# A five-stage decoder layer: every loop of the program written out, with constant waits and addresses

**Profile.** How to read it: one execution, slowest core, us unless ns; L and a number is a source line. 1 busy time by engine, 2 the same in 40 slices (tenths; PEclk the granted TensorE clock), 3 DMA queues, 4 the chain that set the end, 5 groups by cost and what they waited for, 6 DMA issues and landing times. The chain is left out here.

```text
span 3263.3 us, 66181 instructions
## 1 busy us (share of the span) xinstructions
PE 3033.4 (93%) x20536; PEld 2260.4 (69%) x20536; DVE 2375.7 (73%) x5371; ACT 2092.9 (64%) x3974; POOL 476.0 (15%) x388
## 2 busy tenths in 40 slices
PE   7999999789997996999999999999999999999677
PEld 6887888566665785776776767777767677777445
DVE  6444442389998434888888888888888888888678
ACT  2111110389998102998898889888888898899222
POOL 1210220000000001121121112211111121110320
PEclk9999999899999998999999999999999999999887
DMA  5443433699998787112121212121212121210502
GB/s 178 140 133 119 129 120 94 170 217 221 219 222 230 215 253 191 33 47 53 37 62 45 55 35 64 47 53 38 61 45 55 34 65 42 58 46 14 152 0 103
DMA packets 334051, 334.06 MB, mean 102 GB/s; under 512 B 17680, under 2 KB 251856, under 8 KB 333392
## 3 DMA queue, kind: packets, MB, share of 16 engines
q1 hardware_dynamic: 333776, 330.40, 37.7%
HBM read 229.67 MB, written 100.66 MB: 101 GB/s over the span
## 5 line engine op out<-in xcount | busy, mean ns | idle before, releaser
L1135 PE MATMUL d_T<-d_ident,d_prob 128*128 128x128 f32 x6144 | 854.0, 276 | 0.8 <-ACT d_PT L1229 0.8
L1218 ACT ACTIVATE d_prob<-d_prob,d_nmax 128x1608 f32<-128x1608 f32 x512 | 835.9, 1633 | 18.6 <-DVE d_nmax L1283 18.6
L1135 PEld LDWEIGHTS d_T<-d_ident,d_prob 128*128 128x128 f32 x6144 | 744.8, 143 | 56.2 <-ACT d_PT L1235 3.2
L1229 ACT ACTIVATE d_PT<-d_T 128x512 f32<-128x512 f32 x1024 | 597.1, 594 | 219.3 <-PE d_T L1135 217.0
L1283 DVE CUSTOM_DVE_ANT_0 d_prob<-d_SC,cross_mask 128x804 f32<-128x804 f32 x512 | 509.7, 996 | 273.1 <-PE d_SC L1118 259.9
L1118 PE MATMUL d_SC<-cross_K,d_Q 128*128 128x402 f32 x2048 | 649.2, 398 | 59.3 <-issue 42.8
L1283 DVE CUSTOM_DVE_ANT_0 d_prob<-d_SC,cross_mask,d_nmax 128x804 f32<-128x804 f32 x512 | 535.9, 1047 | 1.6 <-PE d_SC L1118 0.8
L1118 PEld LDWEIGHTS d_SC<-cross_K,d_Q 128*128 128x128 f32 x2048 | 312.3, 192 | 305.6 <-issue 188.3
L1157 PE MATMUL d_O<-d_PT,d_V 128*32 128x512 f32 x3072 | 411.3, 608 | 0.3 <-ACT d_PT L1235 0.3
L649 ACT ACTIVATE b_prob<-b_prob,b_nmax 128x128 f32<-128x128 f32 (+3 forms) x512 | 283.6, 555 | 132.6 <-DVE b_nmax L704 132.0
L1294 DVE COPY d_PT<-d_T 128x512 f32<-128x512 f32 x512 | 351.3, 686 | 8.6 <-PE d_T L1135 8.6
(11 more groups left out here) (177 smaller groups left out, 3981.5 us busy)
## 6 DMA issues: line engine op xcount, KB each, us to landing
cross_kraw<-in_ctxT SPq DMA_DIRECT2D x128, 201.0 KB, 3.8
a_wraw<-in_wqkvT SPq DMA_DIRECT2D x48, 512.0 KB, 6.1
qk_hi<-a_st_hi SPq DMA_DIRECT2D x64, 256.0 KB, 2.4
qk_lo<-a_st_lo SPq DMA_DIRECT2D x64, 256.0 KB, 2.3
b_Q<-qk_hi SPq DMA_DIRECT2D x64, 256.0 KB, 4.7
b_Q<-qk_lo SPq DMA_DIRECT2D x64, 256.0 KB, 6.1
b_K<-qk_hi SPq DMA_DIRECT2D x64, 256.0 KB, 7.9
b_K<-qk_lo SPq DMA_DIRECT2D x64, 256.0 KB, 8.4
```

The source lines that it names most:

```text
L1135: last = nc.tensor.transpose(T[:, b, c * P:(c + 1) * P], prob[:, n % RING, (4 * g + c) * P:(4 * g + c + 1) * P], ident[:, :])
L1218: nc.scalar.activation(prob[:, n % RING, :], prob[:, n % RING, :], ACT.Exp, bias=nmax[:, s, 1, n:n + 1], scale=-1.0, accum_out=rsum[:, s, ...
L1229: nc.scalar.activation(PT[:, qt % 2, 4 * g:4 * g + 4, j * P:(j + 1) * P], T[:, slot_of(use), :].rearrange("p (c t) -> p c t", t=P), ACT.Co ...
```

**Starting point.**

- median of 3 runs: 3264.92 us (3261.26 to 3265.86)
- span of the profiled execution: 3263.3 us, 66181 instructions
- TensorE busy: 3033.4 us (93%)
- VectorE busy: 2375.7 us (73%)
- ScalarE busy: 2092.9 us (64%)
- GpSimd busy: 476.0 us (15%)
- mean granted TensorE clock: 0.967 of full speed

**Task.**

```python
def attn(x, wq, wk, wv, wo):            # 32 heads of 32
    q, k, v = rope(proj(wq)), rope(proj(wk)), proj(wv)
    scores = where(causal, q @ k.T / sqrt(32), -inf)
    return merge(softmax(scores) @ v) @ wo.T

def xattn(q, ctx, mask):                # 4 query heads share one of 8 context heads
    scores = q @ ctx.T / sqrt(32) + mask        # 512 x 1601 for each head
    return softmax(scores) @ ctx

def ffn(h):
    query = h @ Wq.T
    router = (query @ Wr.T) @ (aux_keys @ Wr.T).T / sqrt(48) + log_rel
    top = top_k(router, 8)
    w = softmax(query @ aux_keys[top].T / sqrt(64) + log_rel[top])
    aux = (w @ aux_values[top]) @ Wvd.T @ Wvu.T
    u = clip(0.5 * norm_var(h) + 2.5 * sigmoid(gelu(h @ Wu1.T + bu1) @ Wu2.T + bu2), 0, 5)
    gate = sigmoid(gate_w1 * clip((u - 0.5) / 1.5, 0, 1) + gate_bias)   # 0 under 0.05
    return h + gate * aux

x = x + attn(layernorm(x)); x = x + xattn(layernorm(x), ctx, mask); x = x + ffn(layernorm(x))
```

**Patch.**

`pairs` and `fours`, and the plain `Fori` loops of stages C and E, become Python loops that write every iteration out. All waits and addresses in them are then constants. The increments of four semaphores that nobody waits for (`apart`), which stood between some waits and the instruction behind them, go as well. The order of the instructions on each engine, the tiles and the transfers stay as they are.

```diff
-def apart(eng, sem):
-    eng.sem_inc(sem, 1)
-
-def pairs(eng, body, last):
-    for it in (0, 1):
-        body(it, it % 2)
-    with eng.Fori(1, last // 2) as i:
-        for s in (0, 1):
-            body(2 * i + s, s)
-    for it in (last - 1, last):
+def every(eng, body, last):
+    for it in range(last + 1):
         body(it, it % 2)
...
-            pairs(pe, body, last_it)
+            every(pe, body, last_it)
...
-            with pe.Fori(1, B) as b:
+            for b in range(1, B):
...
-                apart(dve, passed["dve"])
...
-def fours(eng, body, lead, behind=0):
-    for t in range(lead):
+def fours(eng, body, behind=0):
+    for t in range(NT + behind):
         body(t, t % 4)
-    with eng.Fori(lead // 4, NT // 4) as b:
-        for m in range(4):
-            body(b * 4 + m, m)
-    for t in range(NT, NT + behind):
-        body(t, t % 4)
```

More of the change, by code:

```diff
@@ L80, in semaphores, with stage_a @@
     return [keep.enter_context(nc.semaphore(f"{stage}_{n}")) for n in names.split()]
-def stage_a(nc, keep, passed, x, wqkvT, rope, ident_d, qk_hi, qk_lo, v_dram):
+def stage_a(nc, keep, x, wqkvT, rope, ident_d, qk_hi, qk_lo, v_dram):
     HT = NT // 2
@@ L451, in __init__, with stage_b @@
         self.raw_in, self.raw_hi, self.ready, self.lows_in = semaphores(nc, keep, "keys", "raw_in raw_hi ready lows_in")
-def stage_b(nc, keep, passed, early, ident_d, causal_d, qk_hi, qk_lo, v_dram, ao_hi, ao_lo):
+def stage_b(nc, keep, early, ident_d, causal_d, qk_hi, qk_lo, v_dram, ao_hi, ao_lo):
     NB = R * QT
@@ L557, in _ @@
             load(0, 0)
-            pairs(sp, body, last_it)
+            every(sp, body, last_it)
             store(last_it - 1, 1 - last_it % 2)
@@ L569, in body @@
                 wait(pool, rb_ready, it)
-                apart(pool, passed["pool"])
                 nc.gpsimd.tensor_copy(rexp[:, :, :, :], rinv[:, s, :].rearrange("p (j q) -> p q j", q=QT)
                                       .unsqueeze(3).broadcast_to([P, QT, R, D])).then_inc(rexp_ready, 1)
-            pairs(pool, body, last_it)
+            every(pool, body, last_it)
         @block.tensor
@@ L688, in body @@
                     behind(it, n, s)
-            pairs(act, body, last_it)
+            every(act, body, last_it)
             for it in (ITS, ITS + 1):
@@ L748, in _ @@
             dve.wait_ge(const_in, 32)
-            pairs(dve, body, last_it)
+            every(dve, body, last_it)
             for it in (ITS, ITS + 1):
@@ L752, in _, with stage_c @@
                     behind(it, n, it % 2)
-def stage_c(nc, keep, passed, wraw, wo_in, keys, mask, mask_in, x, ident_d, ao_hi, ao_lo, x1, q2_hi, q2_lo):
+def stage_c(nc, keep, wraw, wo_in, keys, mask, mask_in, x, ident_d, ao_hi, ao_lo, x1, q2_hi, q2_lo):
     k = Kit(nc, "c")
@@ L818, in _ @@
                 store(0, qt)
-            with sp.Fori(1, B) as b:
+            for b in range(1, B):
                 for qt in range(QT):
@@ L832, in _ @@
             pool.wait_ge(expo_ready, 1)
-            with pool.Fori(0, NT) as t:
+            for t in range(NT):
                 pool.wait_ge(var_ready, t + 1)
@@ L861, in _ @@
             nc.scalar.activation(mask[:, :, :], mask[:, :, :], ACT.Copy, scale=-1.0).then_inc(neg_ready, 1)
-            with act.Fori(1, B) as b:
+            for b in range(1, B):
                 for qt in range(QT):
@@ L916, in _ @@
                                            op1=ALU.add).then_inc(keys.ready, 1)
-            with dve.Fori(1, B) as b:
+            for b in range(1, B):
                 batch(b)
@@ L956, in _, with stage_d @@
             rows_t(B - 1, QT - 1)
-def stage_d(nc, keep, passed, keys, mask, ident_d, ctxT, ctxV, q2_hi, q2_lo, x1, x2):
+def stage_d(nc, keep, keys, mask, ident_d, ctxT, ctxV, q2_hi, q2_lo, x1, x2):
     NB = R * QT
@@ L1043, in load @@
                 wait(sp, sc_done, (it - 1) * NB * 2)
-                apart(sp, passed["sp"])
                 wait(sp, pv_done, (it - 1) * QT)
@@ L1341, in _, with stage_e @@
                     maxima(0, n, 0, half)
-            pairs(dve, body, last_it)
+            every(dve, body, last_it)
             finish(last_it, QT - 1, last_it % 2, FLUSH, ITS)
-def stage_e(nc, keep, passed, ident_d, w1_d, wrT_d, keysT_d, avT_d, wvdT_d, wvuT_d, low_half, vecs_d, scal_d, x2, out):
+def stage_e(nc, keep, ident_d, w1_d, wrT_d, keysT_d, avT_d, wvdT_d, wvuT_d, low_half, vecs_d, scal_d, x2, out):
     N1 = BOT + HU
@@ L1437, in body @@
                     nc.gpsimd.tensor_tensor(out=x_t, in0=hn[:, m % 2, :], in1=x_t, op=ALU.add).then_inc(sum_ready, 1)
-                fours(pool, body, 4)
+                fours(pool, body)
             @block.tensor
@@ L1478, in query_t @@
                     wait(pe, qt_ready, t)
-                    apart(pe, passed["pe"])
                     nc.tensor.transpose(QP[0:BOT, 0:P], qsb[:, m % 2, :], ident[:, :]).then_inc(qt_done, 1)
@@ L1490, in body @@
                         tables()
-                fours(pe, body, 4, 2)
+                fours(pe, body, 2)
             @block.scalar
@@ L1539, in body @@
                         tables()
-                fours(act, body, 4, 2)
+                fours(act, body, 2)
             @block.vector
@@ L1617, in body, with stage_e2 @@
                         cube(t - 2, m)
-                fours(dve, body, 4, 3)
-        stage_e2(nc, keep, passed, ident, X2, keysT, wrT, rkT, AV, lows, WUH, WUL, log_rel, scal, QT_, varh, learn, out)
+                fours(dve, body, 3)
+        stage_e2(nc, keep, ident, X2, keysT, wrT, rkT, AV, lows, WUH, WUL, log_rel, scal, QT_, varh, learn, out)
 def inside(t):
     return not isinstance(t, int) or 0 <= t < NT
-def fours(eng, body, lead, behind=0):
-    for t in range(lead):
+def fours(eng, body, behind=0):
+    for t in range(NT + behind):
         body(t, t % 4)
-    with eng.Fori(lead // 4, NT // 4) as b:
-        for m in range(4):
-            body(b * 4 + m, m)
-    for t in range(NT, NT + behind):
-        body(t, t % 4)
-def stage_e2(nc, keep, passed, ident, X2, keysT, wrT, rkT, AV, lows, WUH, WUL, log_rel, scal, QT_, varh, learn, out):
+def stage_e2(nc, keep, ident, X2, keysT, wrT, rkT, AV, lows, WUH, WUL, log_rel, scal, QT_, varh, learn, out):
     (ones_ready, log_ready, tot_done, chain_s, sig_in, sig_out, gate_in, gate_out, gate_ready, q_ready, rq_done,
@@ L1651, in stage_e2 @@
     GATES_AT = 3
-    LEAD, BEHIND = 8, 4
+    BEHIND = 4
     k = Kit(nc, "f")
@@ L1693, in body @@
                 sp.dma_start(out[bass.ds(t * P, P), :], ob[:, m % 2, :]).then_inc(out_q[m % 2], 16)
-            fours(sp, body, 4)
+            fours(sp, body)
             for s in range(2):
@@ L1753, in body @@
                     weights_t(t - 2, m)
-            fours(pe, body, LEAD, BEHIND)
+            fours(pe, body, BEHIND)
         @block.scalar
@@ L1808, in _ @@
             query(0, 0)
-            fours(act, body, LEAD, BEHIND)
+            fours(act, body, BEHIND)
         @block.vector
@@ L1927, in body @@
                     gates()
-            fours(dve, body, LEAD, BEHIND)
+            fours(dve, body, BEHIND)
 def program(nc, a, out):
@@ L1941, in program @@
     with ExitStack() as keep:
-        passed = dict(zip(("pe", "dve", "pool", "sp"), semaphores(nc, keep, "passed", "pe dve pool sp")))
-        stage_a(nc, keep, passed, a["x"], a["wqkvT"], a["rope"], a["ident"], qk_hi, qk_lo, v_dram)
+        stage_a(nc, keep, a["x"], a["wqkvT"], a["rope"], a["ident"], qk_hi, qk_lo, v_dram)
         cross, proj = Kit(nc, "cross"), Kit(nc, "proj")
@@ L1959, in program @@
                                    (mask[:, :, :], a["mask"], mask_in))}
-                stage_b(nc, keep, passed, early, a["ident"], a["causal"], qk_hi, qk_lo, v_dram, ao_hi, ao_lo)
-                stage_c(nc, keep, passed, wo, wo_in, keys, mask, mask_in, a["x"], a["ident"], ao_hi, ao_lo, x1,
+                stage_b(nc, keep, early, a["ident"], a["causal"], qk_hi, qk_lo, v_dram, ao_hi, ao_lo)
+                stage_c(nc, keep, wo, wo_in, keys, mask, mask_in, a["x"], a["ident"], ao_hi, ao_lo, x1,
                         q2_hi, q2_lo)
-            stage_d(nc, keep, passed, keys, mask, a["ident"], a["ctxT"], a["ctxV"], q2_hi, q2_lo, x1, x2)
-        stage_e(nc, keep, passed, a["ident"], a["w1"], a["wrT"], a["keysT"], a["avT"], a["wvdT"], a["wvuT"], a["low_half"], a["vecs"],
+            stage_d(nc, keep, keys, mask, a["ident"], a["ctxT"], a["ctxV"], q2_hi, q2_lo, x1, x2)
+        stage_e(nc, keep, a["ident"], a["w1"], a["wrT"], a["keysT"], a["avT"], a["wvdT"], a["wvuT"], a["low_half"], a["vecs"],
                 a["scal"], x2, out)
```

**Effect.** Faster: a run takes 2.5% less time than it did.

The changed kernel takes 3186.09 us at the median of four executions (3180.6 to 3186.83 us without the one named below), the kernel before 3263.67 us. The ratio is 0.9754 with a 95% interval of 0.9739 to 0.977, so about 78 us are gone.

What follows compares the result with a forecast made beforehand. TensorE was taken to bound cross-attention; gains of 46 us there, 5 us in self-attention and 3 us in output projection and feed-forward made 54 us, so 3264.9 - 54 is about 3211 us, range 3188 to 3240 us.

Steps and rivals of the forecast that it cites:

- what bounds cross-attention: Cross-attention: TensorE, busy 387.09 of 400 us, is the engine the others wait for, so no buffer hides its pause.
- the pause: Cross-attention: TensorE stands still 3.02 to 3.49 us before the scores of every second iteration, with no engine or transfer named.
- about 14 pauses of 3.3 us, 46 us: Cross-attention: 14 loop passes and the step into the loop give this gain once the code is written out.
- register work and the extra increments: Self-attention and cross-attention: they lie beside busy engines and removing them is worth nothing.
- a gain of 5 us: Self-attention: 14 loop edges of 0.62 us, at most 9 us, counted as 5 since transfers may set the pace.
- the way to a slower kernel: Self-attention: 28 iterations each wait 2.5 us for code, 70 us more, about 3286 us; chance of slower 0.08.
- 3 us together: Output projection and feed-forward part: gain from dropping register work and extra increments, 3 us for both.

**Why the prediction was partly right.**

The direction, the place and the kind of cause were right; the size was too small, 54 us against 78 us, and the time of 3186 us lies 2 us under the range of 3188 to 3240 us. Cross-attention gave 26 us more than was forecast and the output projection and the feed-forward part some 10 us more, while self-attention came out 12 us worse. The errors in part made up for each other, so that the time came as close to the range as it did is partly luck.

The main cause. In cross-attention both TensorE and VectorE ran hardware loops of 13 jumps back over a body that was too long to stay loaded. TensorE's branch took 3.31 to 3.95 us each time, and VectorE's sequencer went on only 2.7 to 3.1 us after its own, which came 1.6 us later, so that the two overlapped. Behind 12 of the 13 pauses TensorE then worked at half its clock for about 3.4 us. Every second iteration took 57.4 us against 51.6 us. With nothing but these two loops written out, the kernel took 3193.05 us, against 3262.76 us before and 3186.09 us with everything written out.

Step by step:

- The prediction took TensorE for what bounds cross-attention, so that a pause of it is paid in full. Right: written out, it is busy 1648 of 1651 us there. But VectorE comes close behind it: with TensorE's jumps alone gone, TensorE waited for VectorE at the same 13 places, 27.6 us in all.
- It read the pause as the jump back to the head of a body too long to be kept. Right. The branch itself shows in the trace with 3.3 to 3.95 us in cross-attention and 0.2 us in self-attention, where the body is four times shorter. With self-attention's loop on TensorE given a body of 14 iterations, the one jump took 8.67 us, and instructions were fetched all through a stage that had fetched none. The Trainium skill, on the page "Runtime: NRT & Kernel Launch" in the section "Instruction fetch mechanics", says that a taken branch whose target is not in the pages of code held at that moment forces a fetch before execution goes on; the trace agrees: in the first of these branches, 3.78 us long, one packet of 16 KB comes on TensorE's instruction queue, and with this loop alone written out the queue brought 141 packets in the whole run and not 171, over two fewer for each of the 13 jumps. For VectorE the body's length was not varied. What shows for it is that its queue brought 71 packets between 1400 and 2920 us with its loop and 33 with that loop written out, and that the gap behind its branch went with the loop.
- It counted about 14 pauses of 3.3 us, 46 us. This term failed: cross-attention gave 72 us. There are 13 jumps, since the last branch falls through. Each costs 5.7 us and not 3.3: the pause is 3.0 to 3.65 us, 3.3 on the average, and the granted clock behind it is 0.61 and then 0.82 over six microseconds, worth 1.7 us more; where the clock did not fall, the iteration took 55.6 us and not 57.3 to 57.9. What is left, about 0.7 us, was not followed up; that TensorE's work takes a moment to fill up again is a guess. 13 x 5.7 is 74 us, and the straight iterations became 0.1 to 0.2 us longer, 2 to 3 us in all. I had counted the idle time in the rows and had not compared the lengths of the iterations, which were there to read. A pause of 9.7 us put into straight code cost 12.2 us and showed the same fall of the clock, so this part needs an idle TensorE and no jump.
- It gave register work and the extra increments nothing in cross-attention, and counted no jump but TensorE's. The worth of nothing was right: with TensorE's and VectorE's loops alone written out the stage took 1654.2 us, against 1651.5 us with everything written out. The count was incomplete: VectorE's jump of 3 us was hidden behind TensorE's. With TensorE's loop alone written out, the kernel took 3232.05 us and the stage gave 27 us; with VectorE's alone, 3261.61 us and nothing; with both, 70 us. The change took both away and so did not need the distinction, but whoever had made the change on TensorE only would have had well under half of it.
- It gave self-attention a gain of 5 us. Wrong: it lost 6.8 us. The other traces bear this out: with its loops kept, the stage took 431.6 to 434.5 us in four kernels, and written out 440.6 to 444.2 us in three. Its jumps were cheap, and 47 packets of instructions now load between 680 and 1030 us, where none did, beside transfers that are 0.91 to 0.92 busy and move the same 219 to 220 GB/s. TensorE waited 7.2 us for keys there, against 3.1 us before. That the added code load is what slows the stage is argued from these numbers and was not isolated; the loss that I had named as the way to a slower kernel, 70 us, was ten times too large.
- It gave the output projection and the feed-forward part 3 us together. Too small: the feed-forward part gave 10.6 us (8.8 in its first half, 1.8 in its second). The 2.4 us between the two traces of the output projection are no gain that can be told from chance, as that stage took 227.8 to 230.8 us in five traces with its loops and 228.3 to 228.8 us in three without. The first half of the feed-forward part took 131.0 to 135.6 us with its loops and 122.3 to 124.2 us without. There VectorE does short dependent operations, and between them stood register instructions of 40 to 64 ns that computed wait values and addresses, 13 of them or 0.60 us in one tile. One tile took 7.8 us before and 7.2 us after:

```profile
3069.92 0.81 DVE L1569 TENSOR_SCALAR e_hn<-e_X,e_mv,e_rstd 128x1024 f32 x1
3077.73 0.81 DVE L1569 TENSOR_SCALAR e_hn<-e_X,e_mv,e_rstd 128x1024 f32 x1
```

```profile
3000.75 0.81 DVE L1550 TENSOR_SCALAR e_hn<-e_X,e_mv,e_rstd 128x1024 f32<-128x1024 f32 x1
3007.94 0.81 DVE L1550 TENSOR_SCALAR e_hn<-e_X,e_mv,e_rstd 128x1024 f32<-128x1024 f32 x1
```

That these instructions are the cause was read from the traces and not tried alone; two of the increments that nobody waits for, of 21 ns each, went from the tile as well.

**What to carry to other kernels.**

Look up a loop's branch in the trace and compare the length of the pass that jumps with that of the pass that does not: the difference, and not the idle time in the rows, is what the jump costs. When engines jump at about the same moment, write out the loops of all whose next instruction comes late after the branch, for a jump that hides behind another shows only once the first is gone. Keep a loop whose body stays loaded, above all where transfers are the limit: its jump cost 0.2 us here, and written out its code had to be fetched, in a stage that then took 6.8 us longer.

**What the runs showed of the hardware that was not expected.**

- A late return from a jump can stand in two ways: TensorE's shows as the branch's own duration (3.31 to 3.95 us), VectorE's as 0.06 us for the branch and then a gap before the next instruction, which starts 2.7 to 3.1 us after the branch's start.
- The body that made VectorE's jump dear was far shorter than TensorE's: some 400 records of the trace in one pass, against some 1840 of TensorE; TensorE's bodies of about 460 records in self-attention and in the output projection jumped in 0.2 us.
- A jump of TensorE over a longer body took 8.67 us in a stage with transfers 0.90 busy, against 3.3 to 3.95 us in cross-attention at 0.20; which of the two makes it dearer is open.
- 68 increments of a semaphore in a row on TensorE's sequencer held TensorE for 9.7 us and followed each other about 150 ns apart, though each stands in the trace with 51 ns.
- Between two executions, of two kernels with the same code for cross-attention and branches as long, that stage differed by 32 us (1723.8 and 1755.9 us), with granted clocks of 0.99 and 0.97 over the stage.
